# Second cross-attention of a two-layer perceiver: maxima taken pairwise, peaks spread by transposes, three key units moved into the opening

## The chip, the cores and the metric

One Trainium2 chip, all 8 cores. The batch has 8 entries, and each core computes one of them with the same program; the cores don't talk to each other. The time is device microseconds of the slowest core, for one execution of the whole network. The kernel before takes 308.51 us (median of three runs, 308.33 to 309.14).

## The reference, cut to what matters

Six blocks work on 64 latents of width 256, each added to `x`: cross-attention to a context of 1024 rows, self-attention, a feed-forward block, a second cross-attention, a second self-attention, a mixture of 32 experts. The change lies in the fourth block, with 16 heads of 64:

```python
xn = layer_norm(x, g_x, b_x)              # the context, 1024 rows
ln = layer_norm(latents, g_l, b_l)        # the latents, 64 rows
q = einsum('bnd,de->bne', ln, Wq)
kv_in = concatenate([xn, ln], axis=1)     # 1088 rows
k, v = split(einsum('bnd,de->bne', kv_in, Wkv), 2, axis=-1)
sim = einsum('bhid,bhjd->bhij', q * scale, k)
sim = where(full_mask, sim, max_neg)
attn = softmax(sim, axis=-1)
out = einsum('bhij,bhjd->bhid', attn, v)
out = layer_norm(out_heads @ Wout, g_o, b_o)
```

## The kernel before, in words

Each engine (TensorE, the vector engine, ScalarE, POOL, and SP for the loads) has its own program, written by hand in order, and they meet at counting semaphores. Heads go in pairs, so that the 128 columns of a tile are two heads of 64 latents; there are 8 pairs. The keys of a score tile lie along the 128 partitions: 8 tiles of context and a ninth, half filled, for the latents (`K9`). Products that need full precision are done in three matmuls of the fast format on a leading and a remaining part (`three`, L71).

*Keys of the second cross-attention.* They depend on the context alone, so they are made early, in 16 units of 512 context rows for one pair (`keys1_make`, L740; six matmuls each), wherever TensorE would wait in earlier blocks. A unit goes to a half of the PSUM bank pair `psB` (`keys1_bank`, L731) and ScalarE takes it to SBUF (`keys1_take`, L759); unit u may start when unit u - 2 is taken. Nine are made in the first self-attention, two at the head of the feed-forward block, one after each of its two square layers (L1024), and three at the start of the second cross-attention (L1186), just ahead of the turn of the normed latents. The first scores wait for all 16 (L1209).

*The second cross-attention* goes in four chunks of two pairs (256 columns). Per chunk `j`:

- TensorE makes scores in five groups (`scores`, L1204): four of two key tiles, and the latent tile; four half banks take turns.
- The vector engine adds the mask to each group on its way to SBUF (`masked`, L1087), then takes the maximum over the nine tiles in two strided reduces, one per pair (`top_of`, L1097).
- TensorE turns these maxima (`turn_top`, L1217); the vector engine reduces them to a peak for each column (`peak_of`, L1104), splits the peak in two parts and multiplies them into an identity matrix (L1108 to L1111); TensorE multiplies this by ones, which puts the peak of each column on all partitions (`spread`, L1224). The vector engine subtracts it from the scores, pair by pair (`shift`, L1115).
- ScalarE does Exp (L242) and a leading part (L249) of each pair, POOL the rest (L255, `cross1_pool`; for the last two pairs the vector engine), and TensorE sums over keys, 27 matmuls a pair (`weigh_sums`, L259). The sums are inverted, normalised, turned and multiplied by the value weights.

On TensorE the sums of a pair are cut around the turn of the maxima of the chunk behind: tiles 0 to 4 before it, tiles 5 to 8 between it and the spread (`TOP_AFTER`, L1252 to L1260). Where it would stand idle it runs filler matmuls (`keep_clock`, L102), two instructions each, as do all plain 32-bit matmuls of 128 columns: 12 before the first turn of maxima and 6 before the first spread.

*Loads.* SP issues all loads in one order, each behind the event that frees its place (L1660). The first five expert loads wait for the latents' keys (`made`, L1657), since they overwrite the transposed context and the key weights; four later ones wait for the scores of a chunk.

## Time and profile before

| | |
|---|---|
| runs | 309.14, 308.51, 308.33 us; median 308.51 |
| profiled execution | 308.96 us, span of its slowest core 307.2 us |
| spans of the eight cores | 307.2, 304.4, 304.2, 306.6, 306.4, 304.2, 304.4, 305.7 us |
| mean granted clock of TensorE | 0.972 to 0.994 |
| TensorE busy | 269.8 us, 88% |
| vector engine busy | 175.8 us, 57% |
| ScalarE, POOL busy | 121.4 us (40%), 61.0 us (20%) |
| moved by DMA | 46.90 MB, 153 GB/s in the mean |

The profile is of one execution on the core that took longest, core 0. Busy shares are averages over blocks with different limits, and TensorE's holds the fillers. What an instruction waits for is read from the timeline: for each group of equal instructions the start, the time up to the end of the last, the engine, the line and what it writes and reads, and in brackets how long the engine had been idle and who released it.

### The profile page before, as it was taken

The numbers are of one execution on the slowest core, as the hardware profiler recorded it, in microseconds if no ns is written. First come the engines' busy times: TensorE is split into PE (matmuls) and PEld (weight loads), VectorE is DVE, ScalarE is ACT, GpSimd is POOL, SyncE is SP. The second block draws the span as 40 slices with busy tenths as digits, with TensorE's granted clock in tenths as the row PEclk, the third lists the DMA queues.
The fourth block names the chain that finished last, engine by engine and source line by source line (L and its number), as shares of the span: only waits on it lengthen the run. The fifth ranks groups of instructions, "written<-read, shape, count | busy, mean of one in ns | idle before, by whom it ended". The sixth has DMA issues, their size and how long they took to land.

```text
span 307.2 us, 4830 instructions; the slowest of 8 cores (304.2 to 307.2 us)
## 1 busy us (share of the span) xinstructions
PE 269.8 (88%) x1908; PEld 214.7 (70%) x1908; DVE 175.8 (57%) x354; ACT 121.4 (40%) x206; POOL 61.0 (20%) x54
## 2 busy tenths in 40 slices
PE   7549999999999999897898879598988898979995
PEld 7536779999998746655565579597977677745552
DVE  4774899877642339552125487988873054473233
ACT  1147123446687537442314303254546222151110
POOL 0061569502242200000320000633330020000000
PEclk9798999999999999999999997999999999997999
DMA  6992579967004996037159699902210299000000
GB/s 144 269 351 109 119 170 325 235 194 225 1 14 170 282 303 235 2 138 209 66 163 274 218 235 322 364 28 103 58 47 0 97 258 364 4 2 0 2 0 10
DMA packets 8935, 46.90 MB, mean 153 GB/s; under 512 B 1488, under 2 KB 1744, under 8 KB 5840
## 3 DMA queue, kind: packets, MB, share of 16 engines
q1 hardware_dynamic: 8912, 46.59, 49.8%
q8 instruction: 15, 0.25, 0.3%
q14 instruction: 8, 0.07, 0.1%
HBM read 42.32 MB, written 0.07 MB: 138 GB/s over the span
## 4 chain that ended last, share of the span: by engine, by line
PE 66%; DVE 20%; issue 5%; DMA 4%; ACT 3%; SPq 1%; DVEq 0%; ACTq 0%
PE psA L1020 5%; DMA slot_a<-in_wk 4%; PE psB L598 4%; DVE workspace L1102 3%; PE psE L1470 3%; PE psA L1214 3%; PE psB L1214 3%; PE psA L74 3%; PE psE L83 3%; PE psA L1456 2%; PE psF L76 2%; PE psF L74 2%; PE psF L75 2%; PE psE L92 2%; PE psB L74 2%
## 5 line engine op out<-in xcount | busy, mean ns | idle before, releaser
L255 POOL TENSOR_TENSOR pl<-workspace,ph 128x1152 fp32r<-128x1152 f32 x6 | 15.9, 2656 | 53.6 <-ACT ph L249 53.6
L74 PE MATMUL psE<-ctx_hi,ph 128*128 128x258 f32 x68 | 20.0, 294 | 3.2 <-POOL pl L255 1.7
L74 PE MATMUL psF<-ctx_hi,ph 128*128 128x258 f32 x68 | 20.2, 296 | 0.0
L76 PE MATMUL psE<-ctx_hi,pl 128*128 128x258 f32 x68 | 19.2, 283 | 0.0
L76 PE MATMUL psF<-ctx_hi,pl 128*128 128x258 f32 x68 | 19.2, 283 | 0.0
L75 PE MATMUL psE<-ctx_lo,ph 128*128 128x258 f32 x68 | 19.2, 283 | 0.0
L75 PE MATMUL psF<-ctx_lo,ph 128*128 128x258 f32 x68 | 19.2, 282 | 0.0
L105 PE MATMUL psE<-ident 128*128 128x128 f32 x120 | 17.4, 311 | 1.5 <-POOL ident L370 1.5
L105 PEld LDWEIGHTS psE<-ident 128*128 128x128 f32 x120 | 16.9, 226 | 1.6 <-POOL ident L370 1.5
L242 ACT ACTIVATE turned<-turned 128x1024 f32<-128x1024 f32 x8 | 8.5, 1063 | 22.9 <-DVE turned L458 22.9
L1102 DVE TENSOR_REDUCE workspace<-workspace 128x128 f32<-128x1152 f32 x8 | 17.3, 2180 | 0.1
L74 PE MATMUL psB<-ctxT_hi,wk_hi 128*128 128x512 f32 x36 | 15.1, 420 | 0.8 <-ACT raw L769 0.8
L74 PEld LDWEIGHTS psE<-ctx_hi,ph 128*128 128x128 f32 x68 | 12.9, 189 | 3.6 <-POOL pl L255 1.9
L242 ACT ACTIVATE workspace<-workspace 128x1152 f32<-128x1152 f32 x8 | 9.3, 1157 | 14.5 <-DVE workspace L1119 14.5
L1417 DVE COPY workspace<-psB 128x128 f32<-128x128 f32 x17 | 5.0, 292 | 17.5 <-PE psB L1463 17.5
L105 PEld LDWEIGHTS psA<-ident 128*128 128x128 f32 x118 | 13.7, 192 | 1.6 <-issue 1.5
L105 PE MATMUL psA<-ident 128*128 128x128 f32 x118 | 14.8, 279 | 0.0
L76 PE MATMUL psB<-ctxT_hi,wk_lo 128*128 128x512 f32 x36 | 14.1, 392 | 0.0
L75 PE MATMUL psB<-ctxT_lo,wk_hi 128*128 128x512 f32 x36 | 14.1, 391 | 0.0
L458 DVE TENSOR_SCALAR turned<-psB 128x1024 f32<-128x1024 f32 x8 | 9.8, 1225 | 7.5 <-PE psB L598 7.3
L74 PE MATMUL psA<-ctxT_hi,wk_hi 128*128 128x512 f32 x28 | 12.2, 437 | 1.1 <-DVE workspace L448 0.7
L75 PEld LDWEIGHTS psF<-ctx_lo,ph 128*128 128x128 f32 x68 | 12.9, 190 | 0.0
(418 smaller groups left out, 678.7 us busy)
## 6 DMA issues: line engine op xcount, KB each, us to landing
workspace<-workspace SPq DMA_DIRECT2D x32, 128.0 KB, 2.7
turned_e<-in_e SPq DMA_DIRECT2D x3, 768.0 KB, 10.1
probs_e<-in_e SPq DMA_DIRECT2D x3, 768.0 KB, 9.1
rows_e<-in_e SPq DMA_DIRECT2D x3, 768.0 KB, 13.8
slot_b<-in_f_w SPq DMA_DIRECT2D x2, 1024.0 KB, 8.5
probs_h<-in_f_h SPq DMA_DIRECT2D x2, 1024.0 KB, 8.5
rows_h<-in_f_h SPq DMA_DIRECT2D x2, 1024.0 KB, 13.7
weights_e<-in_e SPq DMA_DIRECT2D x2, 768.0 KB, 14.6
```

The source lines that it names most:

```text
L74: pe.matmul(out, lh, rh, start=start, stop=False)
L75: pe.matmul(out, lh, rl, start=False, stop=False)
L76: return pe.matmul(out, ll, rh, start=False, stop=stop)
L83: last = pe.matmul(to[N * h:N * h + N, 0:width], xT[:, k, :], w[:, k, h * width:(h + 1) * width], start=(k == 0), stop=(k == KD - 1))
L105: pe.matmul(bank[:, 0:P], k.ident[:, :], k.ident[:, :], start=True, stop=True)
L242: a.activation(pr, pr, ACT.Exp).then_inc(w.exped, 1)
L255: engine.tensor_tensor(w.pl[e % 2][:, 0:w.tiles, :], pr, w.ph[e % 2][:, 0:w.tiles, :].bitcast(F32), ALU.subtract).then_inc(w.rested, 1)
L458: v.tensor_scalar(c.pr, k.psB[:, :].rearrange("p (t q) -> p t q", q=P), CLIP, -CLIP, ALU.min, ALU.max).then_inc(c.clipped, 1)
L598: last = pe.matmul(k.psB[:, t * P:(t + 1) * P], c.kc[j % AHEAD0][:, t * P:(t + 1) * P], k.qd[:, j, :], start=True, stop=True)
L1020: last = pe.matmul(t.sums[g][N * h:N * h + N, :], t.hT[layer % 2][:, slice_, :], w[:, s, h * F0_GROUP:(h + 1) * F0_GROUP], start=(slice_ = ...
L1102: v.tensor_reduce(c.top[:, cols], c.pr[j % 2][:, :, cols].rearrange("p k q -> p q k"), AX.X, ALU.max).then_inc(c.topped, 1)
L1214: last = pe.matmul(cross1_score(k, n)[:, u, e * P:(e + 1) * P], keys, k.qd[:, p, :], start=True, stop=True)
```

## The change

- `peak_of` ends with its reduce. `spread` no longer multiplies ones by a scaled identity: it turns the peak of each column, read as a column repeated 128 times, in two transposes.
- The maxima of chunk 0 are taken pairwise as the mask groups come (`tops_of_first`), in place of two reduces over nine tiles. The other chunks keep `top_of`.
- Key units: none behind the second square layer; one at the norm, followed by 14 fillers; two behind the scores of chunk 0, in place of 12 fillers; one behind the sums of pair 0. The last three get the banks `psE`, `psC` and `psF`. Chunks 0 and 1 wait only for the units they read.
- The rest of pair 0 is computed on the vector engine, after two mask groups of chunk 1, and POOL begins with pair 1.
- The sums of pair 0 all stand ahead of the turn of chunk 1's maxima.
- The first five expert loads wait for the last key unit.

```diff
+UNITS_AT_NORM = 1
+AT_NORM = 14
 def keys1_bank(k, u):
+    if u >= KEY_UNITS - 3:
+        return (k.psE, k.psC, k.psF)[u - (KEY_UNITS - 3)][:, :]
     return k.psB[:, u % 2 * HALF:u % 2 * HALF + HALF]
...
             last.then_inc(t.squared, 1)
-        keys1_make(pe, k, 1)
         turn(layer + 1, 0, t.gelued)
+        if layer == 0:
+            keys1_make(pe, k, 1)
...
 def cross1_pool(pool, k):
-    for e in range(PAIRS - 2):
+    pool.wait_ge(w.rested, w.before + 1)
+    for e in range(1, PAIRS - 2):
         weigh_rest(pool, w, cross1_pair(c, e), e)
...
+    def tops_of_first():
+        pr, tops = c.pr[0], c.tops
+        v.wait_ge(c.masked, 2)
+        chain(v.tensor_tensor(tops, pr[:, 1:3, :], pr[:, 3:5, :], ALU.max))
+        for g in range(2, SCORE_BANKS):
+            masked_group(0, g)
+            v.wait_ge(c.masked, g + 1)
+            chain(v.tensor_tensor(tops, tops, pr[:, 1 + 2 * g:3 + 2 * g, :], ALU.max))
+        masked_group(0, SCORE_BANKS)
+        chain(v.tensor_tensor(tops[:, 0, :], tops[:, 0, :], tops[:, 1, :], ALU.max))
+        v.wait_ge(c.masked, GROUPS9)
+        v.tensor_tensor(c.top, tops[:, 0, :], pr[:, 0, :], ALU.max).then_inc(c.topped, 2)
...
     def peak_of(j):
         v.wait_ge(c.topT, j + 1)
-        chain(v.tensor_reduce(c.peak[:, :], topT, AX.X, ALU.max))
-        chain(v.tensor_copy(c.peak_parts[:, 0, :], c.peak[:, :]))
-        chain(v.tensor_tensor(c.peak_parts[:, 1, :], c.peak[:, :], c.peak_parts[:, 0, :].bitcast(F32), ALU.subtract))
-        need(v, c.spread, j)
-        v.tensor_tensor(c.peaks[:, :, :, :].rearrange("p a c q -> p (a c) q"), k.ident[:, None, :].to_broadcast([P, 4, P]),
-                        c.peak_parts[:, :, :].bitcast(F32).rearrange("p a c -> p (a c)")[:, :, None].to_broadcast([P, 4, P]),
-                        ALU.mult).then_inc(c.peaked, 1)
+        v.tensor_reduce(c.peak[:, :], topT, AX.X, ALU.max).then_inc(c.peaked, 1)
...
+    masked(0, range(2))
+    tops_of_first()
+    peak_of(0)
+    shift(0)
+    for j in range(1, CHUNKS):
+        if j == 1:
+            masked(j, range(2))
+            weigh_rest(v, w, cross1_pair(c, 0), 0)
+            masked(j, range(2, GROUPS9))
...
 def cross1_scalar(a, k):
-    keys1_take(a, k, 3)
+    keys1_take(a, k, UNITS_AT_NORM)
     query_scale(a, k, q)
     a.activation(c.latent_rows, k.psA[0:N, :], ACT.Copy).then_inc(c.latents_copied, 1)
+    keys1_take(a, k, 2)
...
         weigh_lead(a, w, cross1_pair(c, second), second)
+        if j == 1:
+            keys1_take(a, k, 1)
...
 def cross1_tensor(pe, k):
-    keys1_make(pe, k, 3)
+    keys1_make(pe, k, UNITS_AT_NORM)
+    keep_clock(pe, k, k.psF, AT_NORM)
     norm_turn(pe, k, q.n, k.y, k.psC)
...
-            if n == 0:
-                pe.wait_ge(k.p1.taken, KEY_UNITS)
+            if g == 0:
+                pe.wait_ge(k.p1.taken, 4 * (j + 1) if j < 2 else KEY_UNITS)
...
     def spread(j):
         pe.wait_ge(c.peaked, j + 1)
-        for part in range(2):
-            last = pe.matmul(k.psD[:, QQ:2 * QQ], c.ones[:, :], c.peaks[:, part, :, :], start=(part == 0), stop=(part == 1))
+        for e in range(2):
+            last = pe.transpose(k.psD[:, QQ + e * P:QQ + (e + 1) * P], c.peak[:, e:e + 1].to_broadcast([P, P]), k.ident[:, :])
...
-    keep_clock(pe, k, k.psE, 12)
+    keys1_make(pe, k, 2)
     turn_top(0)
-    keep_clock(pe, k, k.psE, 6)
-    pe.wait_ge(c.ones_ready, 1)
+    keep_clock(pe, k, k.psF, 3)
     spread(0)
...
-        weigh_sums(pe, k, w, first, range(0, TOP_AFTER))
+        weigh_sums(pe, k, w, first, range(0, TOP_AFTER) if j > 1 else range(K9))
+        if j == 1:
+            keys1_make(pe, k, 1)
         if j < CHUNKS:
             turn_top(j)
...
-    made = (k.c1.latents_made, 1)
+    made = (k.p1.keys, KEY_UNITS)
```

## Rows read from the trace of the kernel before

**Rows 1.** The page: span, and busy time of TensorE (share, instructions).

```profile
span 307.2 us, 4830 instructions; the slowest of 8 cores (304.2 to 307.2 us)
...
PE 269.8 (88%) x1908; PEld 214.7 (70%) x1908; DVE 175.8 (57%) x354; ACT 121.4 (40%) x206; POOL 61.0 (20%) x54
```

**Rows 2.** Timeline of core 0, feed-forward block: start, us, engine, line, operation.

```profile
151.78 0.44 PE L999 MATMUL psC<-ident,workspace 128*128 128x128 f32 x2
...
152.73 1.95 PE L1020 MATMUL psA<-slot_d,workspace 128*64 128x256 f32 x16 [0.52 <-DVE workspace L942]
...
158.64 0.42 ACT L970 ACTIVATE workspace<-workspace 128x256 f32<-128x256 f32 x1 [3.04 <-DVE workspace L948]
...
160.88 1.95 PE L92 MATMUL psE<-slot_b,workspace 128*64 128x256 f32 x16 [0.72 <-DVE workspace L942]
```

**Rows 3.** Timeline of core 0, the norm, the query projection, and 24 filler records.

```profile
166.87 0.48 DVE L173 SCALAR_TENSOR_TENSOR y<-y,q_norm_rest,workspace 64x256 f32<-64x256 f32 x1
...
168.08 0.33 PE L179 MATMUL psC<-ident,y 64*128 64x64 f32 x2
...
168.80 1.94 PE L83 MATMUL psE<-slot_c,yT 128*64 128x512 f32 x8 [0.38 <-DVE yT L185]
...
179.75 2.84 PE L105 MATMUL psE<-ident 128*128 128x128 f32 x24
```

**Rows 4.** Timeline of core 0, chunk 0 from its scores to its shift.

```profile
175.63 2.05 PE L1214 MATMUL psA<-qd,slot_h 128*128 128x128 f32 x16
...
176.82 0.69 DVE L1094 TENSOR_TENSOR workspace<-psA,c_maskb 128x512 f32<-128x512 f32 x1 [0.39 <-PE psA L1214]
...
180.11 0.41 DVE L1094 TENSOR_TENSOR workspace<-psA,c_maskb 128x256 f32<-128x256 f32 x1
180.56 4.14 DVE L1102 TENSOR_REDUCE workspace<-workspace 128x128 f32<-128x1152 f32 x2
...
185.23 0.43 DVE L1107 TENSOR_REDUCE c_peak<-psD 128x2 f32<-128x256 f32 x1 [0.53 <-PE psD L1221]
...
186.93 0.77 PE L1227 MATMUL psD<-c_spread 128*128 128x256 f32 x2
...
187.73 2.62 DVE L1119 TENSOR_TENSOR workspace<-workspace,psD 128x1152 f32<-128x1152 f32 x2 [0.95 <-PE psD L1227]
```

**Rows 5.** Timeline of core 0, chunk 1, and a rest on the vector engine.

```profile
190.38 1.16 ACT L249 ACTIVATE ph<-workspace 128x1152 fp32r<-128x1152 f32 x1
...
193.25 4.30 DVE L1102 TENSOR_REDUCE workspace<-workspace 128x128 f32<-128x1152 f32 x2
...
199.70 0.50 PE L1227 MATMUL psD<-c_spread 128*128 128x256 f32 x2 [0.18 <-DVE c_spread L1111]
...
200.24 2.62 DVE L1119 TENSOR_TENSOR workspace<-workspace,psD 128x1152 f32<-128x1152 f32 x2 [0.52 <-PE psD L1227]
...
231.44 1.27 DVE pl L255
```

**Rows 6.** Timeline of core 0, chunk 2, ahead of its spread.

```profile
211.96 0.69 DVE L1111 TENSOR_TENSOR c_spread<-ident,c_spread 128x512 fp32r<-128x512 f32 x1
...
212.67 0.29 PE L76 MATMUL psE<-ctx_hi,pl 128*128 128x258 f32 x1
```

**Rows 7.** Expert loads on SP, an issue to its landing, and a step of the chain.

```profile
173.74 1.29 SPq L129 DMA_DIRECT2D turned_e<-in_e  x3
...
slot_h<-in_e SPq DMA_DIRECT2D x1, 768.0 KB, 19.6
...
265.61 1.90 PE psE L92 x16
```

**Rows 8.** Windows: length, busy of PE, PEld, DVE, ACT, POOL, granted clock, DMA share, GB/s; core 0, then core 1.

```profile
186.00:188.00 2.00, 1.96 (x10) 1.69 (x10) 1.01 (x3) 0.00 (x0) 0.00 (x0) 0.51 1.01 369
188.00:190.00 2.00, 2.00 (x14) 2.00 (x14) 2.00 (x2) 0.88 (x1) 0.00 (x0) 0.64 1.02 292
...
190.00:200.00 10.00, 7.21 (x46) 6.81 (x46) 8.61 (x12) 2.95 (x4) 5.25 (x2) 0.83 0.72 244
```

More of the change, by code:

```diff
@@ L1080, in cross1_vector, with masked_group, masked @@
     v.tensor_copy(c.latent_keys[:, :, 0:N], k.psF[:, :].rearrange("p (c n) -> p c n", n=N)).then_inc(c.latents_keyed, 1)
-    v.memset(c.ones.bitcast(F32), 1.0).then_inc(c.ones_ready, 1)
     topT = k.psD[:, 0:QQ].rearrange("p (c q) -> p c q", c=2)
     peakb = k.psD[:, QQ:2 * QQ].rearrange("p (c q) -> p c q", c=2)
-    def masked(j):
-        if j >= 1:
-            v.wait_ge(w.rested, w.before + 2 * j - 2)
-        for g, tiles in enumerate(TILE_GROUPS):
-            n, count = j * GROUPS9 + g, len(tiles)
-            at = slice(tiles[0], tiles[0] + count)
-            v.wait_ge(c.scored, n + 1)
-            v.tensor_tensor(c.pr[j % 2][:, at, :], cross1_score(k, n)[:, 0:count, :],
-                            c.maskb[:, at, None].to_broadcast([P, count, QQ]), ALU.add).then_inc(c.masked, 1)
+    def masked_group(j, g):
+        tiles = TILE_GROUPS[g]
+        n, count = j * GROUPS9 + g, len(tiles)
+        at = slice(tiles[0], tiles[0] + count)
+        v.wait_ge(c.scored, n + 1)
+        v.tensor_tensor(c.pr[j % 2][:, at, :], cross1_score(k, n)[:, 0:count, :],
+                        c.maskb[:, at, None].to_broadcast([P, count, QQ]), ALU.add).then_inc(c.masked, 1)
+    def masked(j, groups):
+        for g in groups:
+            masked_group(j, g)
+    def tops_of_first():
[10 more added lines that the diff above has]
+        v.tensor_tensor(c.top, tops[:, 0, :], pr[:, 0, :], ALU.max).then_inc(c.topped, 2)
     def top_of(j, e):
@@ L1119, in shift @@
             v.tensor_tensor(part, part, peakb[:, None, e, :].to_broadcast([P, K9, P]), ALU.subtract).then_inc(c.shifted, 1)
-    for j in range(CHUNKS):
-        masked(j)
+    masked(0, range(2))
[7 more added lines that the diff above has]
+            masked(j, range(2, GROUPS9))
+        else:
+            v.wait_ge(w.rested, w.before + 2 * j - 2)
+            masked(j, range(GROUPS9))
         top_of(j, 0)
@@ L1127, in cross1_vector @@
         peak_of(j)
-        if j >= 1:
-            weigh_invert(v, k, w, 2 * j - 2)
+        weigh_invert(v, k, w, 2 * j - 2)
         shift(j)
@@ L1167, in cross1_scalar @@
         weigh_lead(a, w, cross1_pair(c, second), second)
+        if j == 1:
+            keys1_take(a, k, 1)
         if j >= 2:
@@ L1257, in cross1_tensor @@
             weigh_turn(pe, k, w, ended, 2)
-        weigh_sums(pe, k, w, first, range(TOP_AFTER, K9))
+        if j > 1:
+            weigh_sums(pe, k, w, first, range(TOP_AFTER, K9))
         if j < CHUNKS:
@@ L1551, in allocate @@
     wkh, wkl = (sc.within(weights_region, f"wk_{u}", n * weights_size, [P, KD, INNER], F32R) for n, u in enumerate(("hi", "lo")))
-    spread = sc.within(weights_region, "c1_spread", 3 * weights_size // 2, [P, S], F32R)
     ws = sb("workspace", [P, 8 * S])
@@ L1608, in allocate @@
     c = k.c1 = Names(w=weighing(K9, PAIRS), n=norm_tensors(sc, "o1_norm", norms, 5, 0), **sems(
-        "c1", "ones_ready latents_hi latents_lo latents_made latents_copied latents_turned latents_keyed scored masked topped topT peaked spread shifted done "
+        "c1", "latents_hi latents_lo latents_made latents_copied latents_turned latents_keyed scored masked topped topT peaked spread shifted done "
         "lifted"))
@@ L1615, in allocate @@
     c.maskb, c.peak = sb("c1_maskb", [P, K9]), sb("c1_peak", [P, 2])
-    c.peaks = spread[:, 0:HALF].rearrange("p (a c q) -> p a c q", a=2, c=2)
-    c.ones = spread[:, HALF:HALF + P]
-    c.peak_parts = spread[:, HALF + P:HALF + P + 4].rearrange("p (a c) -> p a c", a=2)
+    c.tops = ws[:, 6 * S + 5 * D:6 * S + 5 * D + 2 * QQ].rearrange("p (t q) -> p t q", t=2)
     t = k.a1 = Names(n=norm_tensors(sc, "a1_norm", norms, 6, 5), fold=folding(4), **sems(
```

1 line of the change is left out of this document (removed).

## The prediction

> **What bounds the kernel now.** I read the profile's head first: TensorE is busy for 88% of the span and the span of the slowest core is 307.2 us [rows 1]. Such a share hides waits, since it holds filler matmuls that only keep the clock up; so I went on to the timeline of core 0, from the end of the first feed-forward block to the middle of the second cross-attention (158 to 214 us), the stretch that the diff touches. It is a relay. At the end of the feed-forward block TensorE makes a key unit before it turns the last hidden group, and vector and scalar work wait for that turn [rows 2]. At the norm TensorE is making units again when the normed rows are ready [rows 3]. From the first scores on the vector engine leads: five mask groups, two reduces of 4.14 us together, the peak, three small preparations and the shift [rows 4]. The later chunks follow the same circle, with TensorE and vector nearly level [rows 5, 6].
>
> **The change, part by part.** The sum is made on core 0 of the profiled run.
>
> *End of the feed-forward block.* The unit in front of the turn goes. Then the second turn waits for the last Gelu, which ends at 158.64 + 0.42 = 159.06. One layer earlier the same pair (turn, copy, next matmul) took from 151.78 to 152.73, 0.95 us [rows 2]. So the closing matmuls start at about 159.06 + 0.05 + 0.95 = 160.07, not 160.88: **0.81 us** gained. Before the copy TensorE now idles more; I price that under the rivals.
>
> *Norm.* Three units become one. Eight records of 512 columns take 1.94 us [rows 3], so a unit (six records) takes about 1.4. The 14 clock fillers make 28 records; 24 took 2.84 us [rows 3], so about 3.1 here. With the closing matmuls ending 0.81 earlier, at 160.88 + 1.95 - 0.81 = 162.02, unit and fillers end near 166.5. The normed rows are ready at 166.87 + 0.48 - 0.81 = 166.54. The turn, which was at 168.08 behind the units, starts at about 166.60: 1.48 earlier, of which 0.81 was counted, so **0.67 us** more. If the fillers run long they take from this term one for one. ScalarE's take of that unit lies in its wait for the query. All up to the first score is a chain through TensorE that moves with the turn: the first scores go from 175.63 to 174.15 [rows 4].
>
> *Maxima of chunk 0.* Let S be the start of the scores. Masks could start at S + 1.19 (176.82) and the last ended at 180.11 + 0.41 = S + 4.89; the reduces ended at 180.56 + 4.14 = S + 9.07. Now the vector engine does two masks (0.69 each, the second at S + 2.09, since the scores pace them), then maximum, mask, maximum, mask, maximum, the short mask, and two short maxima. A maximum of 128x512 has no row; I take the mask's 0.69 for it and 0.41 for the 128x256 ones, with 0.03 between dependent operations. From S + 2.78: three maxima and two masks 5 x 0.72 = 3.60, short mask 0.43, two short maxima 0.84: S + 7.65. Gain **1.44 us**. The other bound: the subtraction of 1152 elements took 1.27 on this engine [rows 5], which is 0.56 for 512; that would give 0.4 more. Units 13 and 14 go behind the scores on TensorE, S + 4.1 to S + 6.9, ahead of the turn of the maxima at S + 7.7: hidden by 0.8. Their banks are free by then, as the query and the norm have been read. ScalarE's two takes, with the table load for Exp behind them, end some 1.5 us ahead of the first Exp. If the cover were gone, the units would cost 2.8.
>
> *Peak and spread.* Before, the peak's reduce ended at 185.23 + 0.43 = 185.66 and the shift began at 187.73: 2.07 us for three vector operations and two matmuls [rows 4]. Now the reduce is followed by two transposes at once. A pair of transposes with its hand-overs took 185.23 - 184.70 = 0.53 [rows 4]; I take 0.51. Gain **1.56 us**, of which about 0.3 is that the matmuls ran on the lower clock. The transposes load one column, repeated 128 times, as weights. No row shows that: I price it as an ordinary load. It could be as slow as the spread on the lower clock (0.77 against 0.50 [rows 4, 5]), some 0.3 a chunk; it can't gain beyond nothing. By the Trainium skill (TensorE: Matmul & The Clock Gate, section "LDWEIGHTS (loading the stationary operand)") a load's time goes by its number of columns, which would leave the sum as it is.
>
> *Chunk 1.* The rest of pair 0 moves from POOL to the vector engine, behind two masks. Its lead is ready at shift start + 3.81 (190.38 + 1.16 - 187.73), when the two masks are just done; it takes 1.27 [rows 5], with its wait 1.34. That is pushed in front of three masks, two reduces (4.30) and the peak. The shorter peak path gives back 1.22. So shift to shift goes from 12.51 (187.73 to 200.24) to 12.63: **0.12 us lost**. TensorE is not late: it has scores, the 27 sums of pair 0 (from shift start + 5.2), unit 15 and then waits for the maxima. Its earlier start on those sums is gain that nobody collects. POOL starts pair 1 in time.
>
> *Chunks 2 and 3.* The vector engine is ready at 211.96 + 0.69 = 212.65, but twelve sums stand ahead of the spread on TensorE, the last at 212.67 [rows 6]. The shorter vector path therefore gives **nothing** there; at most 0.1 each.
>
> *Loads.* The first five expert loads wait now for the last unit, at about 193, instead of going out at 173.74; four more stand behind them on SP's queue. The slowest of these took 19.6 us to land [rows 7]. Even some 25 us after 193 is far ahead of the attention block's output matmuls at 265.61 and the experts behind them [rows 7]: nothing.
>
> Sum: 0.81 + 0.67 + 1.44 + 1.56 - 0.12 = **4.36 us**. The profiled run took 308.96, with 1.76 around its span of 307.2; 304.6 remains. The median of the runs is 308.51, which gives 304.2. The time is that of the slowest of eight cores, and on cores that kept the clock in the opening 0.3 of the gain is missing; I forecast **304.5 us**.
>
> **The rivals.** *A drop of the clock at the second spread.* The clock does fall in such places: in the opening TensorE had nothing from 182.6 to 184.7, and after that the granted clock was 0.51 (1.2 of the 2.4 GHz), though fillers ran again [rows 3, 4, 8]. Core 1 had a fall between 190 and 200 (0.83 in the mean) [rows 8], where the spreads of core 0 ran at full speed: it hits some cores and not others. The change removes the gap of the opening, but makes one in chunk 1: unit 15 ends about 9.9 us after the shift, the maxima come at 11.2, and no sums stand any more between their turn and the spread at 12.2. Two pairs of transposes in 2.4 us is all. A drop there falls on the scores of chunk 2, which the masks wait for. The rows of the opening's fall, 2 us at 0.51 and 2 us at 0.64, lost 2 x 0.49 + 2 x 0.36 = 1.7 us of TensorE's work [rows 8]; the same here gives **306.2 us**. For it: the likeness to the gap of the opening; against it: the gap is broken twice, and the slowest core must be among those hit. The Trainium skill (TensorE: Matmul & The Clock Gate, Part 4 on transposes) has it that transposes do not count as activity for the clock as matmuls do, which would speak for this rival; what in this trace follows transposes alone does not decide it. The same gap, shorter, arises before the closing matmuls of the feed-forward block.
>
> *The repeated column is slow to load.* This ends on the other side. Eight such loads stand on the path, two in each of four chunks, and nothing hides them. If each took 0.55 us more than an ordinary load, the whole gain would be gone; at 0.75 more the kernel takes 304.5 + 6.0 = **310.5 us**. For it speaks only that no instruction of TensorE reads so now; against it, that the vector engine's preparations read repeated elements at the ordinary 0.69.
>
> *The change does not do what it says.* If the fillers or units outlast their covers at the norm and in the opening (0.67 and up to 2.8 lost) and chunk 1 loses more, for instance with the lead late, about 0.9 remains of the gain: **307.6 us**, within the bound of no change.
>
> **How the numbers follow.** Forecast 0.55, clock drop 0.33, not doing what it says 0.06, slow column 0.04, and 0.02 for something faster still. Maxima at their lower bound and 0.2 in the later chunks give 303.9, and without the extra for the slowest core 303.4; the clock rival with 0.3 twice for the spread reaches 306.8. Range 303.4 to 306.9. The likeliest case alone has 303.6 to 305.6. A measurement here tells about 0.3%, 0.9 us. Faster 0.91, same 0.05, slower 0.04.
>
> **What would show it.** In the changed profile: the norm's turn about 1.5 us earlier; the chunk's maxima ready 7.65 us after the scores' start; reduce to shift in about 0.5; a rest of pair 0 on the vector engine and chunk 1 at 12.6 from shift to shift; chunks 2 and 3 as before. A granted clock of 0.5 behind the second spread speaks for the first rival; a weight load over 0.3 for the second. The prediction is wrong if the second shift comes less than 3 us earlier, or if the time after it grows.

## The result, and the profile after

The changed kernel takes 304.88 us (median of four runs, 303.11 to 305.38), against 308.54 (308.33 to 309.14) for the kernel before, 3.7 us less. The ratio is 0.9859, 95% interval 0.9828 to 0.989, which is 3.4 to 5.3 us: the gain of 1.2 to 1.4% is clear of noise. The forecast was 304.5, and its range of 303.4 to 306.9 holds the time. Some executions of any kernel fall in a slower state, in which the cores of one die show a lower clock (335.55 us in one run of experiment 10); all medians and ratios here are of the others.

The profiled execution took 305.38 us, and its slowest core is now core 6. The page of the changed kernel, span and busy times:

```profile
span 303.5 us, 4818 instructions; the slowest of 8 cores (299.2 to 303.5 us)
...
PE 269.0 (89%) x1906; PEld 212.4 (70%) x1906; DVE 171.6 (57%) x345; ACT 121.7 (40%) x206; POOL 58.4 (19%) x53
```

TensorE is busy about as long as before (269.0 and 269.8 us), in a span 3.7 us shorter [rows 1]. Where the time went is in the timeline. This is core 6 from the last Gelu of the feed-forward block to the turn of the normed rows (start, us, engine, line, operation, and in brackets idle time and releaser):

```profile
159.25 0.42 ACT L975 ACTIVATE workspace<-workspace 128x256 f32<-128x256 f32 x1 [3.04 <-DVE workspace L953]
159.72 0.44 PE L1004 MATMUL psC<-ident,workspace 128*128 128x128 f32 x2 [0.61 <-ACT workspace L975]
160.19 0.42 DVE L947 COPY workspace<-psC 128x256 f32<-128x256 f32 x1 [0.62 <-PE psC L1004]
160.76 1.95 PE L92 MATMUL psE<-slot_b,workspace 128*64 128x256 f32 x16 [0.61 <-DVE workspace L947]
...
164.14 3.29 PE L105 MATMUL psF<-ident 128*128 128x128 f32 x28
...
166.76 0.48 DVE L173 SCALAR_TENSOR_TENSOR y<-y,q_norm_rest,workspace 64x256 f32<-64x256 f32 x1
...
167.36 0.34 PE L179 MATMUL psC<-ident,y 64*128 64x64 f32 x2
```

The turn is now released by the Gelu, 0.05 us behind it, and no unit stands in between. The closing matmuls start 1.10 us after the Gelu's end (159.67 to 160.76); before it was 1.82 (159.06 to 160.88) [rows 2]. The last filler starts at 167.15 and ends at 167.43 in the profile, where the ends of matmuls are modelled and overlap; the normed rows are ready at 167.24. So fillers and rows now end together, and the turn follows at 167.36 [rows 3 for before].

The same view, from the first scores to the shift of chunk 0:

```profile
174.88 2.05 PE L1242 MATMUL psA<-qd,slot_h 128*128 128x128 f32 x16
...
176.97 0.69 DVE L1097 TENSOR_TENSOR workspace<-psA,c_maskb 128x512 f32<-128x512 f32 x1 [0.20 <-PE psA L1242]
177.70 0.69 DVE L1108 TENSOR_TENSOR workspace<-workspace 128x512 f32<-128x512 f32 x1
178.42 0.69 DVE L1097 TENSOR_TENSOR workspace<-psB,c_maskb 128x512 f32<-128x512 f32 x1
...
181.32 0.42 DVE L1097 TENSOR_TENSOR workspace<-psA,c_maskb 128x256 f32<-128x256 f32 x1
...
182.17 0.43 DVE L1116 TENSOR_TENSOR workspace<-workspace 128x256 f32<-128x256 f32 x1
182.65 0.20 PEld L1249 LDWEIGHTS psD<-ident,workspace 128*128 128x128 f32 x2 [1.15 <-DVE workspace L1116]
182.65 0.44 PE L1249 MATMUL psD<-ident,workspace 128*128 128x128 f32 x2 [0.73 <-DVE workspace L1116]
183.13 0.42 DVE L1128 TENSOR_REDUCE c_peak<-psD 128x2 f32<-128x256 f32 x1 [0.53 <-PE psD L1249]
183.60 0.19 PEld L1255 LDWEIGHTS psD<-ident,c_peak 128*128 128x128 f32 x2
183.61 0.43 PE L1255 MATMUL psD<-ident,c_peak 128*128 128x128 f32 x2
184.07 2.62 DVE L1134 TENSOR_TENSOR workspace<-workspace,psD 128x1152 f32<-128x1152 f32 x2 [0.53 <-PE psD L1255]
```

L1097 is a mask and L1108 a maximum of two tiles (PE is TensorE, PEld its weight loads, DVE the vector engine, ACT ScalarE): each 0.69, one every 0.72 us, and no 4.14 us of reduces at the end [rows 4]. From the first score to the turn of the maxima it is 7.77 us, before 9.13. From the peak's reduce the way to the shift is one pair of matmuls (0.43), and the turn-to-shift time is 1.42 us.

The shifts of the later chunks, and the rest of pair 0 now on the vector engine (L255):

```profile
187.91 1.36 DVE L255 TENSOR_TENSOR pl<-workspace,ph 128x1152 fp32r<-128x1152 f32 x1
...
194.25 0.60 ACT L774 ACTIVATE raw<-psF 128x512 f32<-128x512 f32 x1 [4.05 <-PE psF L76]
...
195.21 0.44 PE L1249 MATMUL psD<-ident,workspace 128*128 128x128 f32 x2 [1.00 <-DVE workspace L1123]
...
196.63 2.62 DVE L1134 TENSOR_TENSOR workspace<-workspace,psD 128x1152 f32<-128x1152 f32 x2 [0.45 <-PE psD L1255]
...
209.61 2.62 DVE L1134 TENSOR_TENSOR workspace<-workspace,psD 128x1152 f32<-128x1152 f32 x2
...
223.44 2.62 DVE L1134 TENSOR_TENSOR workspace<-workspace,psD 128x1152 f32<-128x1152 f32 x2
```

Shift to shift: 12.56, 12.98, 13.83 us. The line of 194.25 is ScalarE's take of unit 15: on TensorE the unit ends just there, 1 us ahead of the turn. That will matter for the clock (experiment 3).

The steps of the relay, on core 0 of both profiled executions. In the changed kernel all eight cores agree within 0.05 us on each; in the kernel before the step from turn to shift varies, as its clock does (2.68 on cores with the full clock there, 2.97 on cores 0 and 3), and chunk 1 is 12.34 to 12.56.

| step | before | after | gain | forecast |
|---|---|---|---|---|
| last Gelu's end to closing matmuls | 1.82 | 1.10 | 0.72 | 0.81 |
| to the norm's turn | 7.20 | 6.59 | 0.61 | 0.67 |
| to the first scores | 7.55 | 7.52 | 0.03 | 0 |
| to the turn of the maxima | 9.13 | 7.77 | 1.36 | 1.44 |
| to the shift | 2.97 | 1.42 | 1.55 | 1.56 |
| chunk 1, shift to shift | 12.51 | 12.56 | -0.05 | -0.12 |
| chunk 2 | 13.01 | 12.97 | 0.04 | 0 |
| chunk 3 | 13.90 | 13.85 | 0.05 | 0 |
| sum | 68.09 | 63.78 | 4.31 | 4.36 |

Core 0 ends at 302.9, and 307.2 - 4.31 is 302.9: behind the fourth shift nothing changed. That the profiled execution ends at 303.5 is core 6's: its last Gelu ended at 159.67, 0.61 later than core 0's before, and 307.2 - 4.31 + 0.61 = 303.5.

### The profile page after: what moved, and what is told of

Its sections match the earlier page's. It is cut to its first block, busy times and chain, and to the rows that moved or that the text cites. A ratio compares the mean times of both kernels' runs of the same rounds, so it can differ in the third digit from the quotient of the medians.

```text
span 303.5 us, 4818 instructions; the slowest of 8 cores (299.2 to 303.5 us)
## 1 busy us (share of the span) xinstructions
PE 269.0 (89%) x1906; PEld 212.4 (70%) x1906; DVE 171.6 (57%) x345; ACT 121.7 (40%) x206; POOL 58.4 (19%) x53
## 4 chain that ended last, share of the span: by engine, by line
PE 64%; DVE 21%; issue 5%; DMA 4%; ACT 3%; SPq 1%; DVEq 0%; ACTq 0%
PE psA L1025 5%; PE psB L598 4%; DMA slot_a<-in_wk 4%; PE psE L1500 3%; PE psE L83 3%; PE psA L74 3%; PE psA L1486 2%; PE psF L74 2%; PE psF L76 2%; PE psF L75 2%; PE psF L105 2%; PE psA L76 2%; PE psE L92 2%; PE psA L75 2%; DVE workspace L1123 2%
## 5 line engine op out<-in xcount | busy, mean ns | idle before, releaser
L255 POOL TENSOR_TENSOR pl<-workspace,ph 128x1152 fp32r<-128x1152 f32 x5 | 13.3, 2662 | 51.0 <-ACT ph L249 51.0
L105 PE MATMUL psE<-ident 128*128 128x128 f32 x84 | 12.4, 317 | 1.5 <-POOL ident L370 1.5
L105 PEld LDWEIGHTS psE<-ident 128*128 128x128 f32 x84 | 12.2, 234 | 1.6 <-POOL ident L370 1.5
L1123 DVE TENSOR_REDUCE workspace<-workspace 128x128 f32<-128x1152 f32 x6 | 13.1, 2205 | 0.1
L75 PEld LDWEIGHTS psE<-ctx_lo,ph 128*128 128x128 f32 x68 | 12.9, 190 | 0.0
L74 PEld LDWEIGHTS psF<-ctx_hi,ph 128*128 128x128 f32 x68 | 12.9, 190 | 0.0
L255 DVE TENSOR_TENSOR pl<-turned,ph 128x1024 fp32r<-128x1024 f32 x8 | 10.3, 1292 | 4.5 <-ACT ph L249 4.5
L76 PEld LDWEIGHTS psE<-ctx_hi,pl 128*128 128x128 f32 x68 | 12.9, 189 | 0.0
```

What stands on the lines that cost most here:

```text
L74: pe.matmul(out, lh, rh, start=start, stop=False)
L75: pe.matmul(out, lh, rl, start=False, stop=False)
L76: return pe.matmul(out, ll, rh, start=False, stop=stop)
L105: pe.matmul(bank[:, 0:P], k.ident[:, :], k.ident[:, :], start=True, stop=True)
L255: engine.tensor_tensor(w.pl[e % 2][:, 0:w.tiles, :], pr, w.ph[e % 2][:, 0:w.tiles, :].bitcast(F32), ALU.subtract).then_inc(w.rested, 1)
L1123: v.tensor_reduce(c.top[:, cols], c.pr[j % 2][:, :, cols].rearrange("p k q -> p q k"), AX.X, ALU.max).then_inc(c.topped, 1)
```

## The experiments

Eleven kernels ran. Most undo or add one part of the changed kernel; 5, 6, 8 and 11 build on others and say so. Ratios are to the kernel before, run beside them on the same chip (its medians 308.3 to 309.1), so they compare with 0.9859. Since the kernel before differs by 0.8 us from chip to chip, differences of totals are worked out from the ratios (0.001 is 0.3 us); they are uncertain by about 1.2 us, and the weight lies on the steps. "Low stretch" is a stretch of a core's windows where the granted clock is near 0.5. A core's times are quoted as above: turn of the maxima to shift, then shift to shift for chunks 1, 2, 3.

### 1. The old peak and spread back

```diff
-        v.tensor_reduce(c.peak[:, :], topT, AX.X, ALU.max).then_inc(c.peaked, 1)
+        chain(v.tensor_reduce(c.peak[:, :], topT, AX.X, ALU.max))
+        chain(v.tensor_copy(c.peak_parts[:, 0, :], c.peak[:, :]))
+        chain(v.tensor_tensor(c.peak_parts[:, 1, :], c.peak[:, :], ...
+        v.tensor_tensor(c.peaks[...], k.ident[...], c.peak_parts[...], ALU.mult).then_inc(c.peaked, 1)
...
-            last = pe.transpose(k.psD[...], c.peak[:, e:e + 1].to_broadcast([P, P]), k.ident[:, :])
+            last = pe.matmul(k.psD[:, QQ:2 * QQ], c.ones[:, :], c.peaks[:, part, :, :], ...)
...
-    keep_clock(pe, k, k.psF, 3)
+    keep_clock(pe, k, k.psF, 6)
```

> The changed kernel with the old way to spread the peaks back (three more vector operations, a multiplied identity, two matmuls with ones; six fillers ahead of the first spread). Relay theory: the reduce of the peak to the shift goes from 0.52 back to 1.7 us in chunks 0 and 1, so first scores to first shift is 9.2 + 1.2 = 10.4 us and first to second shift 12.56 + 1.2 = 13.8; the later chunks stay at 13.0 and 13.8, since sums stand ahead of the spread on TensorE there. Total + 2.4 us. Rival (TensorE sets chunk 1, behind its sums and unit 15): the first to the second shift stays at 12.6 and the total gives + 1.2.

Measured: 308.26 us, ratio 0.9973 (0.9942 to 1.0004), 3.5 us more than the changed kernel. Turn to shift 2.68 to 2.69 on all cores (+1.26); chunk 1 13.75 on four cores, up to 14.08 (+1.19 where nothing disturbs). Chunk 2 is 13.01 on core 3 alone and 14.08 to 15.51 on the seven others. Windows of cores 0 and 3 (length, busy time of PE, PEld, DVE, ACT, POOL, granted clock, DMA share, GB/s), core 0 first:

```profile
194.00:196.00 2.00, 0.44 (x2) 0.20 (x2) 1.40 (x4) 0.42 (x1) 0.00 (x0) 0.99 0.00 0
196.00:198.00 2.00, 1.09 (x5) 1.10 (x6) 1.16 (x4) 0.47 (x1) 0.00 (x0) 0.50 0.73 255
...
196.00:198.00 2.00, 1.80 (x16) 1.80 (x17) 1.48 (x3) 0.47 (x1) 0.00 (x0) 1.00 1.02 418
```

Between unit 15 and the spread TensorE now waits 1.04 us for the maxima, does the two transposes (0.44 us), and waits another 1.65 for the three preparations; then core 0 gets 0.50 and core 3 the full clock, and the chunk behind shows it. So the new peak path is worth its 2.4 us in the opening and chunk 1, and it also closes the gap that a low clock grows from. That second part the expectation did not have.

### 2. The two strided reduces back in chunk 0

```diff
-    masked(0, range(2))
-    tops_of_first()
+    masked(0, range(GROUPS9))
+    top_of(0, 0)
+    top_of(0, 1)
```

> The changed kernel with the two strided reduces back in chunk 0. Relay theory: first scores to the turn of the maxima 9.1 instead of 7.75 us, all else moves by it: + 1.35 us. Rival (the two key units behind the scores had hidden the gain, or the clock): TensorE now has a gap of 2.2 us ahead of that turn; if the clock falls after it, as it did in the kernel before, another 0.3 us in the spread, so + 1.7.

Measured: 306.70 us, ratio 0.992 (0.9896 to 0.9944). First scores to turn 9.20 on all cores, +1.43. Turn to shift 1.42 on four cores, but 2.09 to 2.44 on cores 0, 1, 2 and 6. Windows of core 0 of this kernel, then the second of them in the changed kernel:

```profile
180.00:182.00 2.00, 0.00 (x0) 0.00 (x0) 2.00 (x2) 1.83 (x2) 0.00 (x0) 1.00 0.00 0
182.00:184.00 2.00, 1.90 (x9) 1.91 (x10) 0.47 (x2) 0.00 (x0) 0.00 (x0) 0.51 0.00 0
```

```profile
182.00:184.00 2.00, 1.95 (x17) 1.91 (x18) 0.95 (x2) 1.24 (x1) 0.00 (x0) 1.00 0.00 0
```

The maxima are late here and TensorE stands for 2.18 us ahead of their turn, against 0.75 in the changed kernel; 0.51 follows. The four cores that kept the clock had waited nearly as long (2.14 to 2.15). The pairwise maxima are worth 1.4 us, and on four of eight cores another 0.7 to 1.0 through the clock. The total is 1.9 us more than the changed kernel's.

### 3. Units, fillers and loads as before

```diff
-UNITS_AT_NORM = 1
-AT_NORM = 14
+UNITS_AT_NORM = 3
+AT_NORM = 0
...
+        keys1_make(pe, k, 1)
         turn(layer + 1, 0, t.gelued)
-        if layer == 0:
-            keys1_make(pe, k, 1)
...
-    keys1_make(pe, k, 2)
+    keep_clock(pe, k, k.psE, 12)
...
-        if j == 1:
-            keys1_make(pe, k, 1)
...
-    made = (k.p1.keys, KEY_UNITS)
+    made = (k.c1.latents_made, 1)
```

> The changed kernel with the key units where they were (one ahead of the turn behind the second square layer, three at the norm, all in psB, 12 fillers behind the scores) and with the expert loads released by the latents' keys again. Relay theory: end of the last Gelu to the closing matmuls 1.8 instead of 1.1 us, closing matmuls to the norm's turn 7.2 instead of 6.6, shift to shift unchanged: + 1.3 us. Rival (the load order matters, or the units cost in chunk 1): shift to shift changes by more than 0.2 us, or the total by something other than 1.3.

Measured: 308.03 us, ratio 0.9967 (0.9942 to 0.9992), 3.3 us more than the changed kernel. Gelu to closing matmuls 1.82 and on to the turn 7.20 to 7.23: +1.34, as expected. Chunk 1 is 12.47 to 12.50 (12.98 on core 6). But chunk 2 is 12.95 and 12.98 on cores 2 and 3 and 14.56 to 15.28 on the six others. Windows of this kernel on core 0:

```profile
192.00:196.00 4.00, 1.21 (x10) 0.77 (x9) 3.09 (x4) 0.34 (x1) 0.55 (x1) 1.00 0.96 343
196.00:198.00 2.00, 2.00 (x14) 2.00 (x13) 1.92 (x2) 0.67 (x2) 0.00 (x0) 0.59 0.08 31
198.00:200.00 2.00, 2.00 (x12) 2.00 (x12) 1.90 (x3) 1.91 (x3) 0.04 (x1) 0.55 0.03 8
```

and of the changed kernel on core 0:

```profile
194.00:196.00 2.00, 0.88 (x6) 0.64 (x7) 1.05 (x3) 0.64 (x2) 0.00 (x0) 1.00 0.00 0
196.00:198.00 2.00, 2.00 (x20) 2.00 (x20) 1.97 (x2) 0.67 (x2) 0.00 (x0) 1.00 0.92 307
```

This is the fall of the clock at the second spread, on six cores of eight, at 1.6 us or more: the prediction's first rival, with nearly its price (1.7). It comes when unit 15 no longer stands between the sums of pair 0 and the turn of the maxima: TensorE's wait ahead of that turn is 2.27 to 2.31 us, with the unit 1.00. With the unit there it came on none of eight cores. This kernel changes the loads and the fillers of the opening as well, so that it is the wait rests on the other runs: in experiment 6 the unit is gone from chunk 1 too, but TensorE has no wait over 0.6 us there, and no core falls; in experiments 1 and 4 the loads are late and cores do fall, behind waits. The unit costs chunk 1 less than 0.1 us; what it is worth is the clock.

### 4 and 5. The rest of pair 0 on POOL, without and with matmuls in the wait

```diff
-    pool.wait_ge(w.rested, w.before + 1)
-    for e in range(1, PAIRS - 2):
+    for e in range(PAIRS - 2):
...
-            masked(j, range(2))
-            weigh_rest(v, w, cross1_pair(c, 0), 0)
-            masked(j, range(2, GROUPS9))
+            masked(j, range(GROUPS9))
```

and for the second kernel, ahead of the sums of pair 0, also nine fillers:

```diff
+        if j == 1:
+            pe.wait_ge(k.p1.taken, KEY_UNITS - 1)
+            keep_clock(pe, k, k.psC, 9)
```

> The changed kernel with the rest of pair 0 on POOL again. Theory: the vector engine has its maxima 1.3 us earlier, but TensorE gets pair 0 1.3 us later and stands in its 27 sums and unit 15 until 11.2 us after the shift, so the first to the second shift stays at 12.6 (12.4 to 12.8) and the total the same. Rival A (the vector engine alone sets chunk 1): first to second shift 11.3, total - 1.3 us. Rival B (the earlier sums are the gain of this part): total + 1.3 us.

> The kernel with the rest of pair 0 on POOL, and now nine fillers between the scores of chunk 1 and the sums of pair 0, where TensorE had a gap of 2.5 us. Clock theory: the low stretches between 188 and 194, which seven of eight cores showed, go away, and the first to the second shift is 12.64 us on all cores, as on the one core without a low stretch (14.1 to 14.2 on the others). Rival (POOL's late rest itself makes the 14.1): it stays at 14.1.

Measured: 304.95 us, ratio 0.987 (0.9843 to 0.9898), and with the fillers 305.24, ratio 0.989 (0.9864 to 0.9915). Chunk 1 without them is 12.64 on core 2 and 13.97 to 14.18 on the seven others; with them 12.66 to 12.68 on all eight. The 12.6 that was expected without fillers came on one core alone; the low clock had not been reckoned with. Windows at 190 us of three cores: without fillers a core that fell (3), then one that did not (2),

```profile
190.00:192.00 2.00, 2.00 (x11) 2.00 (x11) 2.00 (x1) 0.00 (x0) 1.48 (x1) 0.50 0.00 0
...
190.00:192.00 2.00, 2.00 (x17) 1.88 (x16) 1.13 (x1) 0.00 (x0) 0.52 (x1) 1.00 0.00 0
```

and with fillers core 3:

```profile
190.00:192.00 2.00, 2.00 (x17) 1.92 (x17) 1.36 (x1) 0.00 (x0) 0.77 (x1) 1.00 0.00 0
```

POOL takes about twice the vector engine's time for a rest, TensorE waits some 2.6 us for it between scores and sums, and the clock falls behind that wait. Nine fillers in the wait (it is 0.59 then), and nothing else, take the fall away: what brings the low clock is what TensorE did just before. The medians show none of this: in the kernel with fillers the slowest profiled core had its last Gelu at 159.96 and a low stretch at 275 us besides. The mean span of the eight cores shows it: 302.3 us without fillers and 300.7 with them, over four runs each, while the kernel before beside them had 305.4 and 305.2. What a section gains on seven cores is not in the total when the core that ends last is late for another reason; I read these runs by their steps.

### 6. The same, with unit 15 in the wait of chunk 2

To the kernel with fillers: the last unit goes to chunk 2, ahead of the turn of its maxima.

```diff
-        if j == 1:
-            keys1_take(a, k, 1)
...
+            if j == 2:
+                keys1_take(a, k, 1)
...
-        if j == 1:
+        if j == 2:
+            pe.wait_ge(w.normed, w.before + 2)
             keys1_make(pe, k, 1)
```

> As the run with POOL and nine fillers, and unit 15 moved from chunk 1 into chunk 2, ahead of the turn of its maxima, where TensorE has a gap of 1.37 us. If TensorE's sums and the unit set chunk 1 there, the first to the second shift falls from 12.64 to 11.3 us and the second to the third stays at 13.0 (the unit of 1.4 fits the gap): 1.2 us faster than the changed kernel. Rival (the unit was what kept the clock up in chunk 1): a low stretch after the second spread, and the second to the third shift at 14.6.

Measured: 302.67 us, ratio 0.9811 (0.9789 to 0.9833). Chunk 1 11.30 to 11.32 on all cores, chunk 2 13.02 to 13.06, no low stretch in the section. With the rest on POOL and the unit out of chunk 1, and the wait filled, the chunk gives 1.25 us, nearly what the rest cost there on the vector engine (1.26 later maxima). Experiment 5 shows that taking the rest off the vector engine alone gives nothing: POOL delivers it later, so that TensorE's sums of pair 0 start 6.6 us after the shift (5.3 in the changed kernel), and with unit 15 behind them TensorE sets the chunk in place of the vector engine. Both have to go.

### 7. Pairwise maxima in all four chunks

```diff
-            masked(j, range(2, GROUPS9))
...
-            masked(j, range(GROUPS9))
-        top_of(j, 0)
+            masked(j, range(2))
+        tops_of(j)
...
-        top_of(j, 1)
```

> The changed kernel with the maxima taken pairwise in all four chunks, not only in the first. Relay theory: the maxima are there 1.1 us earlier in chunk 1 (first to second shift 11.5), and in chunks 2 and 3 TensorE's gap ahead of their turn, 1.37 and 1.34 us, closes (11.7 and 12.5): 3.7 us faster than the changed kernel. Rival (TensorE or the chain of Exp and sums sets these chunks as well): shift to shift stays within 0.3 us of 12.56, 12.97 and 13.84.

Measured: 313.04 us, ratio 1.0131 (1.0092 to 1.017): 1.3% more than even the kernel before. Shift to shift 13.70 to 13.96, 13.37 to 17.83, 16.75 to 17.28. I had expected almost 4 us less than the changed kernel, so that theory fell. Timeline of the kernel's slowest core, core 3, in chunk 1 and, from 206.82 on, at the end of chunk 2:

```profile
188.08 0.69 DVE L1108 TENSOR_TENSOR workspace<-workspace 128x512 f32<-128x512 f32 x1
...
189.23 2.66 POOL L255 TENSOR_TENSOR pl<-workspace,ph 128x1152 fp32r<-128x1152 f32 x1 [33.03 <-ACT ph L249]
189.53 2.91 DVE L1112 TENSOR_TENSOR workspace<-workspace 128x512 f32<-128x512 f32 x1
192.48 0.69 DVE L1097 TENSOR_TENSOR workspace<-psA,c_maskb 128x512 f32<-128x512 f32 x1
193.20 0.69 DVE L1112 TENSOR_TENSOR workspace<-workspace 128x512 f32<-128x512 f32 x1
...
206.82 2.62 POOL L255 TENSOR_TENSOR pl<-workspace,ph 128x1152 fp32r<-128x1152 f32 x1 [3.59 <-ACT ph L249]
207.05 2.67 DVE L1114 TENSOR_TENSOR workspace<-workspace 128x256 f32<-128x256 f32 x1
```

The same maximum takes 0.69 us, and 2.91 when POOL's rest has started 0.30 ahead of it; POOL's ends at 191.89 and the maximum 0.55 later, at 192.44. In chunk 2 it is 3.04 beside POOL's from 200.57 to 203.23, ending at 203.77. A maximum of half the size, 0.41 us elsewhere, takes 2.67 and ends 0.28 behind POOL's. So the time goes not by the size but by POOL: each runs almost wholly after POOL's end. The masks beside it (an input in PSUM) keep their 0.69, and the strided reduces (one input) ran beside POOL in 4.30 where they took 4.14 [rows 4, 5]. TensorE then waits longer, and on core 3 low stretches follow in each chunk (196 to 200, 210 to 214, 227 to 231); the 17 us of the later chunks come of both.

### 8. Pairwise maxima in chunk 1, POOL held back

To see whether it is the neighbour: the maxima in chunk 1 too, and POOL's first rest waits until they are done.

```diff
+        if e == 1:
+            pool.wait_ge(c.topped, 4)
```

> The changed kernel with the maxima of chunk 1 taken pairwise too, and POOL's rest of pair 1 held back until they are done; chunks 2 and 3 keep the reduces. With pairwise maxima in every chunk one maximum had taken 2.91 us instead of 0.69, and it ended 0.55 us after POOL's rest did. If the vector engine can't run an operation with two inputs in SBUF beside POOL, all maxima of chunk 1 take 0.69 here and the first to the second shift is 11.5 us. Rival (the maxima were slow for another reason, such as their operands): it is 13.7 again.

Measured: one run, 303.8 us. Chunk 1 11.48 to 11.50 on all cores, chunks 2 and 3 as in the changed kernel. Timeline of core 0:

```profile
190.24 0.69 DVE L1114 TENSOR_TENSOR workspace<-workspace 128x512 f32<-128x512 f32 x1
191.69 0.69 DVE L1114 TENSOR_TENSOR workspace<-workspace 128x512 f32<-128x512 f32 x1
...
193.82 2.63 POOL L255 TENSOR_TENSOR pl<-workspace,ph 128x1152 fp32r<-128x1152 f32 x1 [36.93 <-DVE workspace L1119]
```

With POOL quiet every maximum has its 0.69 and the chunk is 1.07 us shorter than in the changed kernel, 2.2 shorter than in experiment 7, which is what one maximum had been held up there (2.91 - 0.69). The cause is shown for chunk 1: the maximum waits for POOL's instruction, as long as that lasts. The total is of a single run and is not compared.

### 9. Fillers ahead of the first turn in the experts

```diff
+        if j == AHEAD - 1:
+            keep_clock(pe, k, k.psB[:, HALF:2 * HALF], 8)
```

> The changed kernel with eight fillers in the mixture of experts, between the first four projections and the first turn, where TensorE waits 2.1 us for the routing weights. Theory: the low stretch near 275, which cores 0 and 6 showed, goes away; third... the time from the last shift to the end of the span is 78.5 us on all cores, not 80.05 on those, and the median falls by about 0.9 us, while the section of the change stays as it is. Rival (the spread of the runs comes from the start of the kernel): the median stays within 0.3 us.

Measured: 302.96 us, ratio 0.9821 (0.9793 to 0.9849). In the changed kernel two cores of the profiled execution, 0 and 6, had a low stretch between 272 and 278 us, and took 80.1 and 80.0 us from the last shift to their end; the others 78.5. Windows of core 6 of the changed kernel, then core 3 (the slowest) of this one:

```profile
274.00:276.00 2.00, 2.00 (x13) 1.07 (x11) 0.55 (x2) 0.28 (x1) 0.00 (x0) 0.66 0.00 0
276.00:278.00 2.00, 2.00 (x11) 0.81 (x9) 0.46 (x2) 0.28 (x1) 0.00 (x0) 0.50 0.00 0
```

```profile
274.00:276.00 2.00, 2.00 (x19) 1.11 (x17) 0.84 (x4) 0.28 (x1) 0.00 (x0) 1.00 0.00 0
276.00:278.00 2.00, 2.00 (x19) 1.14 (x17) 0.66 (x3) 0.28 (x1) 0.00 (x0) 1.00 0.00 0
```

With fillers no core has the stretch and all take 78.4 to 78.5. The ratio falls by 0.0038, 1.2 us, where about 0.9 was expected, and the mean span of the eight cores is 1.1 less (300.8 to 299.7); the intervals of the two ratios overlap. The change did not touch this place: cores 0 and 3 of the kernel before took 80.0 as well. But it has a part in which core is the slowest.

### 10. All sums ahead of the turn in chunks 1 to 3

```diff
-        weigh_sums(pe, k, w, first, range(0, TOP_AFTER) if j > 1 else range(K9))
+        weigh_sums(pe, k, w, first, range(K9) if j < CHUNKS else range(0, TOP_AFTER))
...
-        if j > 1:
+        if j == CHUNKS:
```

> The changed kernel with all 27 sums ahead of the turn of the maxima in chunks 2 and 3 as well, none between turn and spread. If those twelve sums are what the spread waits for there, turn to shift is 1.42 us in every chunk, and the sums (1.44) just fill the gap ahead of the turn (1.37 and 1.34): the second to the third shift 11.9 instead of 12.97, the third interval 12.8 instead of 13.84, 2.1 us faster than the changed kernel. Rival (the clock falls in the new gap behind the turn, or ScalarE's chain sets the chunks): shift to shift above 12.5 and 13.4.

Measured: 302.55 us, ratio 0.9824 (0.9796 to 0.9852). Turn to shift 1.42 in every chunk, chunk 2 11.89 to 11.94 as expected, chunk 3 13.28 to 13.30 where 12.8 was expected. Behind each spread stand the value matmuls, which need ScalarE's copy of the turned sums. The twelve sums had covered that copy; now TensorE waits for it, and the scores of the last chunk start 1.66 us after the spread's start instead of 1.11. The same wait stands behind the last spread: ScalarE's first Exp there starts 1.97 us after the shift instead of 1.47, and from the last shift to the end it is 79.0 us instead of 78.5 on cores without the low stretch. So the section is 1.6 us shorter, and 1.1 remain at the end; the ratio has 1.1 as well, though its interval overlaps that of the changed kernel. So the short peak path could be collected in the later chunks too: what had stopped it was the twelve sums ahead of the spread [rows 6], not the engines' load.

### 11. Together

The rest of pair 0 on POOL, unit 15 and four fillers between the scores of chunk 1 and the sums of pair 0, all sums ahead of the turn, and the fillers of experiment 9.

> The changed kernel with what the runs gave: the rest of pair 0 on POOL, unit 15 and four fillers between the scores of chunk 1 and the sums of pair 0, all sums ahead of the turn in chunks 1 to 3, eight fillers while the experts' routing is computed. First to second shift 11.3, then 11.9 and 12.8; last shift to the end 78.5 on all cores. Against the changed kernel 1.25 + 1.1 + 1.05 in the chunks and up to 1.9 by the fillers in the experts: 299.7 us, 2.9% below the kernel before. Rival (the gains don't add, for the clock falls in chunk 1 or behind the turns): 301.5 or more.

Measured: 301.08 us, ratio 0.9763 (0.9742 to 0.9784), against 299.7 expected. Shift to shift 11.33 to 11.35, 11.89 to 11.93, 13.26 to 13.30. It beats both kernels: 2.4% less than before, about 1% less than the changed one. The cores of the profiled execution end between 296.2 and 299.3 us; the last is core 2, whose last Gelu ended at 159.38, where the others had 156.31 to 158.24. Toward the 1.4 us that are missing to the expectation go 0.5 in chunk 3 and 0.5 behind the last shift (78.9 to 79.0), both as in experiment 10 and by the same wait. The rest is within what the starts of the cores differ by.

## Why the prediction was right, and where it was not

**The sum.** 4.36 us were forecast between the last Gelu and the fourth shift of core 0, and 4.31 came; the eight cores of before differ there by 0.4 at most (67.65 to 68.09), as the prediction's extra of 0.3 for a core that kept the clock had it. In the median 3.7 came where the forecast had 4.0. The low end of the stated range, 303.4, is 0.2 below what its own terms give (303.9 less 0.3).

**End of the feed-forward block**, 0.81 forecast, 0.72 measured. The turn starts 0.05 after the Gelu and takes 0.47 as taken, but from the copy's start to the closing matmuls it is 0.57, against 0.48 one layer earlier. This term was over-sized by 0.09: the row one layer earlier was not quite the same step.

**Norm**, 0.67 forecast, 0.61 measured. The 28 filler records start 0.11 us apart and so fill 3.1 us of TensorE, as taken (by the record, to the modelled end of the last, it is 3.29, as 24 had 2.84). The last of them starts 0.09 ahead of the normed rows, and the turn starts 0.12 behind the rows where 0.06 was taken. It is tight: by this, 0.1 more of fillers would be about 0.1 more of time. Experiment 3 undoes both terms and gets 1.34 back (0.72 + 0.61 = 1.33).

**Maxima of chunk 0**, 1.44 forecast, 1.36 measured, and 1.43 when taken back by itself (experiment 2). The prediction's own figures give 9.07 - 7.65 = 1.42, not 1.44. The maximum that had no row costs the mask's 0.69, as taken, and not the bound of 0.56; the miss is spread over the steps (they end at 7.72 after the scores' start, forecast 7.65).

**Peak and spread**, 1.56 forecast, 1.55 measured, on core 0, whose matmuls there had run on the low clock. In experiment 1 the old path costs 1.26 more at the full clock, which is the 0.3 that was named. The repeated column loads as any other: 0.19 us for two loads of 128 columns, where the turn's two ordinary ones just ahead took 0.20; the matmuls 0.43. The rival of a slow column needed 0.55 more for each and is refuted. The Trainium skill (TensorE: Matmul & The Clock Gate, section "LDWEIGHTS (loading the stationary operand)") has a load's time go by its number of columns, and the trace agrees.

**Chunk 1**, 0.12 lost forecast, 0.05 measured. The vector engine's rest took 1.36 by its record, but the next instruction starts 1.28 behind its start; the maxima come 1.26 later than before (11.14 after the shift, 9.88 before), where 1.34 was taken, and the peak path gives back 1.20. TensorE is not late, as predicted: it waits 1.00 us for the maxima. But it is not far behind either: with the rest on POOL it sets the chunk (12.66, experiment 5), and only with unit 15 gone as well does the chunk fall to 11.31 (experiment 6).

**Chunks 2 and 3**, nothing forecast, 0.04 and 0.05 measured, and for the reason given: experiment 10 lifts the twelve sums and 1.6 us come out of the two chunks.

**Loads.** The first expert loads now go out at 194.24 on core 6, and nothing waits for them: from the last shift to the end it is 78.5 us on cores without the low stretch, before and after.

**The clock at the second spread.** This rival had 0.33 and did not happen, on any of the eight profiled cores. The central case held, in part by luck: nothing in the prediction showed that the gap left was short enough, and with small changes to the same place (experiments 1 and 3) the clock does fall, on seven and six cores, at 1.1 to 2.5 us. Its times were right too: the unit ends 10.1 us after the shift (9.9 in the prediction) and the turn comes at 11.1 (11.2). The step that failed in it was the likeness to the opening's gap. Unbroken waits of 2.1 to 2.6 us brought the fall on four to seven cores (experiments 2, 3 and 4), and so did 1.0 and 1.65 with two transposes between, on seven (experiment 1); 1.00 and then 0.52, with the transposes between, did so on none. The prediction saw the gap that unit 15's end leaves, but not what the unit does ahead of it: in its absence the wait is 2.27 and six cores lose at least 1.6 us. By the Trainium skill (TensorE: Matmul & The Clock Gate, Part 4) transposes don't count for the clock as matmuls do; in experiment 1 the clock fell though two transposes stood in the gap, which goes with it; in the changed kernel two stood in a shorter one and it kept up. No run here had other matmuls in their place.

**The parts don't add.** Undone one at a time, they cost 3.5, 1.9 and 3.3 us (experiments 1 to 3), 8.7 together, of a change worth 3.7 by the medians and 4.3 by its ratio. By the steps of undisturbed cores it is 2.45, 1.43 and 1.34. Each part covers for the others: with one taken back a gap grows somewhere, and behind it the clock falls on some cores.

**The total.** What the forecast did not have is which core ends last. The last Gelu's end varies from 156.9 to 159.7 us over the cores, and two cores lose 1.6 us in the experts; the runs, 303.1 to 305.4, differ by these two as far as the one profiled execution shows. That is wider than any term of the sum, so that the median came within 0.4 us of the forecast is in part luck. The windows of the first 30 us show lowered clocks of different length on the cores, the longest on the two that are latest (0.83 and 0.66 in the second and third 10 us of cores 0 and 6); whether these make the late starts was not tried.

## What to carry to other kernels

Before an instruction with two inputs in SBUF is put on the vector engine, look at what POOL does then: reduces of one input, slower by themselves, may be the faster choice. When work is moved away from a place, price the gap that it leaves on TensorE by the clock behind it, and not only the work's own time; and put movable work (a unit, a few fillers) into the longest wait that the critical engine has left. Where the end is set by the slowest of eight cores, measure a change of a per cent by its steps on every core and by the mean of the cores, and look in the windows for the stretch that only the slowest ones show.

## What the hardware showed

- **The vector engine behind POOL.** A vector maximum of two SBUF tiles of 128x512 took 2.91 to 3.04 us when POOL's subtraction (2.66) had just started before it, and ended 0.55 after it; 0.69 without. One of 128x256 took 2.67 instead of 0.41 and ended 0.28 after it. Masks with one input in PSUM were not touched (0.69 at 219.09, inside POOL's 218.48 to 221.60). The Trainium skill (SBUF — State Buffer, section "SBUF: two separate sides") says that the two engines share a pair of ports under an exclusive lock, taken by a vector instruction with two SBUF inputs against a POOL instruction that reads SBUF, and held for the whole instruction; the trace agrees (experiments 7 and 8), and the other way round as well: that POOL instruction of 218.48 started 0.11 behind a maximum and took 3.12 instead of 2.66.
- **The clock fell after short waits.** Waits of TensorE of about 2.15 us (experiment 2) and 2.6 us (experiment 4) were followed by the level of 1.2 GHz on four and seven cores of eight, and on the others not, with the same program. A fall cost 0.7 to 2.5 us. Ahead of the experts' first turn all eight cores of the changed kernel waited 1.78 us, and on cores 0 and 6 alone it followed.
- **A weight operand of one repeated column** loads in the ordinary time (0.19 us for two, 0.20 for two ordinary ones), so that the matrix engine turns and spreads a column in one step, 0.43 us for two.
